# Two-layer graph network: the second layer's adj tiles loaded in pairs of pairs, 1 MB at a time

**Trace summary.** How to read it: one execution, slowest core, us unless ns; L and a number is a source line. 1 busy time by engine, 2 the same in 40 slices (tenths; PEclk the granted TensorE clock), 3 DMA queues, 4 the chain that set the end, 5 groups by cost and what they waited for, 6 DMA issues and landing times.

```text
span 351.8 us, 6502 instructions
## 1 busy us (share of the span) xinstructions
PE 337.8 (96%) x2460; PEld 319.8 (91%) x2460; DVE 274.2 (78%) x478; ACT 264.4 (75%) x364; POOL 58.8 (17%) x113
## 2 busy tenths in 40 slices
PE   8898999999999999998998999999999999999992
PEld 7898999999999999987987989899999899898892
DVE  3578988888888888786678658987669976688775
ACT  4668677888888873869889849988869998497630
POOL 1317133222322222220000001100003000020012
PEclk9999999999999999999999999999999999999999
DMA  7967333353375103344733311441302623111001
GB/s 237 360 226 238 122 121 122 120 150 130 133 115 197 60 1 126 115 91 75 156 106 115 119 60 61 160 143 60 119 2 92 208 76 105 61 62 60 2 15 45
DMA packets 13662, 40.14 MB, mean 114 GB/s; under 512 B 3392, under 2 KB 5568, under 8 KB 11968
## 3 DMA queue, kind: packets, MB, share of 16 engines
q1 hardware_dynamic: 13632, 39.74, 35.6%
HBM read 37.63 MB, written 2.11 MB: 113 GB/s over the span
## 4 chain that ended last, share of the span: by engine, by line
PE 70%; DVE 12%; DMA 10%; ACT 3%; issue 2%; POOL 1%; POOLq 0%; SPq 0%; ACTq 0%; DVEq 0%
PE e_acc L937 13%; PE e_acc L939 13%; PE e_acc L938 13%; PE agg L937 6%; PE agg L938 5%; PE agg L939 5%; DMA sl_scratch<-nodecols 3%; PE e_acc L933 3%; PE agg L933 3%; DMA rows<-adj_t 3%; DVE e_lo L781 2%; PE g_out L937 2%; PE g_out L939 2%; PE g_out L938 2%; DMA rows<-adj 2%
## 5 line engine op out<-in xcount | busy, mean ns | idle before, releaser
L939 PE MATMUL e_acc<-h_hi,e_lo 128*128 128x258 f32 x256 | 72.3, 282 | 0.0
L938 PE MATMUL e_acc<-h_lo,e_hi 128*128 128x258 f32 x256 | 72.3, 282 | 0.0
L937 PE MATMUL e_acc<-h_hi,e_hi 128*128 128x258 f32 x256 | 72.2, 282 | 0.0
L937 PE MATMUL e_acc<-x_hi,blk_hi 128*128 128x256 f32 x224 | 64.2, 286 | 0.0
L939 PE MATMUL e_acc<-x_hi,blk_lo 128*128 128x256 f32 x224 | 63.0, 281 | 0.0
L938 PE MATMUL e_acc<-x_lo,blk_hi 128*128 128x256 f32 x224 | 62.8, 280 | 0.0
L781 DVE TENSOR_TENSOR e_lo<-e,e_hi 128x1024 fp32r<-128x1024 f32 x32 | 39.1, 1223 | 20.5 <-ACT e_hi L525 20.4
L937 PE MATMUL agg<-ct_hi,x_hi 128*128 128x512 f32 x128 | 50.4, 394 | 2.4 <-DVE agg_lo L787 1.4
L939 PE MATMUL agg<-ct_hi,x_lo 128*128 128x512 f32 x128 | 50.1, 392 | 0.0
L938 PE MATMUL agg<-ct_lo,x_hi 128*128 128x512 f32 x128 | 50.1, 391 | 0.0
L938 PEld LDWEIGHTS e_acc<-h_lo,e_hi 128*128 128x128 f32 x256 | 48.4, 189 | 1.1
(11 more groups left out here) (125 smaller groups left out, 653.5 us busy)
## 6 DMA issues: line engine op xcount, KB each, us to landing
c<-adj_t SPq DMA_DIRECT2D x32, 512.0 KB, 3.3
rows<-adj SPq DMA_DIRECT2D x13, 1024.0 KB, 4.8
x<-x SPq DMA_DIRECT2D x3, 512.0 KB, 6.6
rows<-adj_t SPq DMA_DIRECT2D x3, 512.0 KB, 5.8
out<-z SPq DMA_DIRECT2D x3, 512.0 KB, 3.2
rows<-adj SPq DMA_DIRECT2D x2, 512.0 KB, 6.9
sl_rows<-sl_scratch SPq DMA_DIRECT2D x4, 256.0 KB, 5.7
w_f<-w_cat SPq DMA_DIRECT2D x1, 520.0 KB, 6.1
```

Of the source, the lines that this page charges most:

```text
L937: nc.tensor.matmul(dst, hi, mv_hi, start=start, stop=False)
L938: nc.tensor.matmul(dst, hi, mv_lo, start=False, stop=False)
L939: return nc.tensor.matmul(dst, lo, mv_hi, start=False, stop=stop)
```

**Timings so far.**

| | before |
|---|---|
| median of 3 runs | 352.76 us (352.5 to 355.59) |
| profiled execution | 353.63 us, span 351.8 us |
| PE busy | 337.8 us (96%) |
| DVE busy | 274.2 us (78%) |
| ACT busy | 264.4 us (75%) |
| granted TensorE clock, mean | 0.998 |
| DMA moved | 40.14 MB, mean 114 GB/s |

**Computes.**

```python
# layer 1
head = (adj > 0).astype(f32)
inc  = adj + head / max(sqrt(sum(head * head, -1)), 1e-12)
x    = layernorm(x + (inc @ x) / sum(inc, -1))
# layer 2
g_in   = adj @ x                                   # "agg" in the kernel
attn_a = sigmoid(concat([g_in, x], 1) @ Wa.T + ba) # attn_b likewise, with Wb, bb
h      = x @ W_sa
e      = where(adj != 0, exp(-leaky_relu(s_left[:, None] + s_right[None, :], 0.01)), 0)
x_a    = (e / (sum(e, 1) + 1e-5)) @ h
x_b    = adj @ (x @ W_gcnb) + b_gcnb
x      = layernorm(x + sigmoid(attn_a * x_a + attn_b * x_b))
```

**Change tried.** The four places of 512 KB become two places of 1 MB, with the same memory in all. One load brings the pairs 2k and 2k+1 into place k % 2 and signals one semaphore of two; it waits until both pairs that were in the place, 2k-4 and 2k-3, are split and masked. The engines still work on the same views of 128 x 1024, one pair at a time.

```diff
-        c = [sb(f"c{i}", [P, 2, GN], F32) for i in range(4)]
+        c_two = [sb(f"c{i}", [P, 4, GN], F32) for i in range(2)]
+        c = [c_two[i // 2][:, i % 2 * 2:i % 2 * 2 + 2, :] for i in range(4)]
...
-        c_in = [sem(f"c_in{i}") for i in range(4)]
+        c_in = [sem(f"c_in{i}") for i in range(2)]
...
-            return t[:, :, :].rearrange("p j n -> p (j n)")
+            return t[:, 0:2, :].rearrange("p j n -> p (j n)")
...
-            def load_pair(m):
-                if m < 4:
+            def load_two_pairs(k):
+                if k < 2:
                     sp.wait_ge(inc_done, ALL_PARTS)
                 else:
-                    sp.wait_ge(ctlo_done, m - 3)
-                    sp.wait_ge(mask_done, m - 3)
-                sp.dma_start(flat(c[m % 4]), adj_t[m]).then_inc(c_in[m % 4], 16)
+                    sp.wait_ge(ctlo_done, 2 * k - 2)
+                    sp.wait_ge(mask_done, 2 * k - 2)
+                sp.dma_start(c_two[k % 2][:, :, :].rearrange("p (m j) n -> p m (j n)", m=2),
+                             adj_t[2 * k:2 * k + 2].rearrange("m p n -> p m n")).then_inc(c_in[k % 2], 16)
...
             for m in range(NP):
-                load_pair(m)
+                if m % 2 == 0:
+                    load_two_pairs(m // 2)
...
             def cols_hi(m):
-                act.wait_ge(c_in[m % 4], 16 * (m // 4 + 1))
+                act.wait_ge(c_in[m // 2 % 2], 16 * (m // 4 + 1))
```

**Estimate beforehand.** TensorE was taken to set the pace in the second layer. Added waits of 3 (first group), 2.4 (second), 2.4 (third) and 0.9 (end) make 8.7 us, from 352.8 to about 361; predicted 361.0 us, between 355.5 and 365.5.

**After the run.** The kernel now needs 4.4% more time.

| | before | after |
|---|---|---|
| median | 352.98 us (352.5 to 355.59, 4 runs) | 367.44 us (366.31 to 370.89, 4 runs) |
| ratio, 95% interval | | 1.0441 (1.04 to 1.0482) |
| profiled execution | 353.63 us, span 351.8 us | 366.31 us, span 364.5 us |
| PE busy | 337.8 us (96%) | 343.2 us (94%) |
| granted TensorE clock, mean | 0.998 | 0.981 |

The change makes the kernel slower: 4.4% by the ratio, 14.5 us in the medians, 12.7 us in the two profiled spans.

The account below looks back on a forecast made before the run.

Parts of the forecast that it names:

- the lost lead: Second layer: the ring from load to mask takes about 11 us, as long as TensorE's own time, leaving no lead.
- The second group: Second layer: load of pairs 16 and 17 lands at 232.3, agg_lo ends at 239.3, TensorE stands for 2.4 us.
- The first group: Second layer, first group: loads are later still and agg_lo was already late; about 3 us.
- The end: Kernel's end: load of pairs 30 and 31 lands at 317.4, its cast waits; about 0.9 us reaches the closing steps.
- The terms of 3 and 0.9: Microseconds added by late loads in the second layer's first group (about 3) and at the kernel's end (about 0.9).
- the sum: Whole kernel: 3 + 2.4 + 2.4 + 0.9 = 8.7 us of added time, from 352.8 to about 361.
- The way to the other side: 1 MB lands in about 4 us, VectorE's backlog hides the rest: 353.5 us; within 1% was given 0.16.

**Why the prediction was wrong in its size and right on the lost lead.**

The main cause of the slowdown is lost lead. A load leaves only when both earlier pairs of its place are masked, and both new pairs count as there only when the whole megabyte has landed, 4.8 us later. The load, the cast of its first pair, and the relu, exp and mask of the pair before it then follow one another in a ring, and one turn takes 10.8 us, with the wait for the landing in it. ScalarE's waits for loads rose from 2.2 to 20.6 us, and TensorE's for agg_lo from 1.4 to 6.6 us. Either of two cures alone takes nearly all of the loss away. With the mask reading ct_hi, so that a place is free one step earlier, the same 16 loads of 1 MB gave 353.8 us. With the late release kept but two loads of 512 KB in place of one of 1 MB it was 354.1 us. The kernel before took 352.1 us beside them, and the changed kernel 367.4 us against 353.0.

Point by point:

- That ScalarE and VectorE have just enough lead, and that TensorE would stand before a group's first agg product: right. The trace after has these stands, three of them, of 1.87, 2.48 and 2.23 us. It also has one of 2.39 us at pair 4, in the first group, which the prediction did not have.
- The second group: the prediction had the load of pairs 16 and 17 land and its cast start at 232.3, agg_lo end at 239.3 and TensorE stand 2.4 us. By then the kernel ran 5.0 us late. With these 5.0 us added, the forecast times are 237.3 and 244.3; the trace has 237.5 and 244.4, and a stand of 2.48 us. In the next group it was 2.23.
- The first group, said to be about 3 us late: 3.5 us. The load of pairs 4 and 5, issued at 157.8 in place of 153.5 for the first of them, made the stand of 2.39 us at pair 4, where there was one of 0.96 before.
- The end, said to be 0.9 us: 0.86. The terms of 3 and 0.9 were given without a working, so that they came near says less than the second group does.
- These terms make 8.7 us as forecast and 9.4 us as measured. (352.8 and 8.7 make 361.5, which was written as about 361.)
- The step that failed is the sum: it took every stand as the length of its wait and let TensorE go on at full pace, which put the price of the clock at nothing. In the profiled execution the granted clock dropped to its lower level (1.2 GHz) at three of the four stands, for about 3.4 us each. In two of the three this was not hidden by data that were late anyway, and it added 1.55 and 1.69 us. A group with such a fall took 52.2 us and one without it 50.3 us, in the same execution. With transposes filling most of the stands the clock stayed at 1.0, and the first of these groups took 50.5 us. Without these 3.2 us the profiled execution (366.3 us) would lie inside the range of 355.5 to 365.5. The timed runs do not resolve this share: 1.0348 with transposes in all four stands (1.0294 to 1.0402) and 1.0441 without (1.04 to 1.0482).
- The trace of the kernel before could not price this: its two longest stands beside the loads, 0.96 and 1.45 us, were followed by a clock of 1.00.
- Spans give 9.4 + 3.2 = 12.6 of 12.7 us. The medians are 14.5 us apart; the profiled execution was the fastest of four. Two more traces show where more can come from. In one of the changed kernel, 2.7 us longer, a load of 1 MB landed after 12.7 us. In one with transposes before groups 2 to 4, the slowest of its four runs, another landed after 13.6 us and TensorE stood 9.8 us. How often that happens is open, and so is the last 1.8 us of the medians.
- The way to the other side, a landing in 4 us with the rest hidden, did not come: the landing was 4.8 us, as the first layer's loads of the same size had shown.

On the size of a request two pages of the Trainium skill bear. "DMA: Bandwidth & Descriptors", in the section "Anatomy of one DMA — SWDGE (gpsimd) path", fits a transfer, on another issue path than this kernel's, as about 2.0 us plus bytes over 436 GB/s; an estimate from it is 3.2 us for 512 KB and 4.4 us for 1 MB, and the profiles here have 3.3 and 4.8. So one large load is dearer than a small one in the time until its first byte may be used. It was not cheaper as a whole either: two loads of 512 KB, issued 0.4 us apart, had both landed 4.7 us after the first issue. "Perfetto Trace Analysis", in the section "DMA Optimizations", says that larger transfers use the memory better, and that with engines mostly idle a split into smaller ones may let work start sooner. Here the DMA engines were busy 27 to 31% of the second layer's middle part in the changed kernel, and the split was the better side: with it the kernel stood at 1.0059 of the time before, without it at 1.0441.

**What to carry to other kernels.**

When loads are merged and the memory stays the same, count the lead, not the issues. A place is now freed by the later of its two tiles and filled only by the whole transfer. Write down the ring (load, uses, last use, load) and set its length against the pace of the engine that sets the time. Here a turn of 10.8 us stood against 11.3 us of TensorE for two pairs inside a group (agg products at 220.0 and 231.3 before). The ring is hardly the faster of the two, so by these figures a lead that is lost at a group's end is not won back by the next group's start. Then price each new stand of TensorE with the pace after it as well as with its wait. Where no trace has a stand of like length, as here, widen the range upwards by what a fall of the clock would cost.

**What the runs showed of the hardware.**

- TensorE's granted clock fell to its lower level at stands of 1.87, 2.39, 2.48 and 2.55 us, and one such fall came about 1 us after the work had begun again. It did not fall after others: stands of 2.23 and 2.49 us in the changed kernel, and one of 2.00 us with the loads halved, were followed by a clock of 1.00. So a stand's length alone does not tell.
- A load that is issued just ahead of the store of 512 single elements to `sl_scratch` can land very late. The load of pairs 2 and 3 took 9.4 us in the first trace of the changed kernel, 12.7 in the second and 11.5 with transposes in all four stands; it also leaves 0.4 us behind another megabyte. The load of pairs 4 and 5, alone, took 6.1 us in one execution and 13.6 in another, and in the latter the DMA engines moved next to nothing from 162.3 us until it counted as landed at 171.1. The median of these loads is 4.8. The store itself took 11 to 13 us. That the store is the cause was not tried.
